# An adaLN block kernel with its prologue reordered and the hidden activations turned in two halves

### Which function is being tuned?

```python
mod = (_silu(L0_c) @ L0_wmod).reshape(L0_c.shape[0], 6, 1, -1)      # c: (2, 512), wmod: (512, 3072)
sa, ca, ga, sb, cb, gb = (mod[:, n] for n in range(6))
ga = (2 * (ga >= 0) - 1) * jnp.maximum(jnp.abs(ga), 0.25)            # gb likewise
h = _layernorm(x) * (1 + ca) + sa
# attention: xn = h / |h| * sqrt(512) * gamma;  q, kv, a = split(xn @ W_qkva.T);  a = sigmoid(a)
# y = scan over rows of y[t] = a[t] * y[t-1] + kv[t];  result q * y
x = x + ga * attention(h)
h = _layernorm(x) * (1 + cb) + sb
# ffn: fp4_linear quantises both operands in blocks of 16 (width 1408)
# hid = silu(fp4_linear(h, w_gate)) * fp4_linear(h, w_up);  result fp4_linear(hid, w_down)
x = x + gb * ffn(h)
```

### Which lines change?

- SyncE loads in another order: modulation part 1 goes ahead of group 0 of x, group 1 of x comes before the turning of group 0, and the whole copies of w_gate, w_up and w_down, which ScalarE issued, are issued by SyncE.
- The modulation rows of batch 0 are computed first, those of batch 1 after six of the twelve weight turns.
- VectorE alone applies (1 + ca) and sa to group 0; before, GpSimd did two of the four tiles.
- The gate ga is computed as one row per batch (4 steps of 512 columns) and turned by 4 small transposes; before, 16 steps computed it as columns.
- In groups 0, 1 and 3 some of VectorE's steps change places. The loads of groups 2 and 6 of x change places.
- In the FFN the hidden activations are turned by two DMAs for each tile, the high half as soon as it is there, and the down product goes through all high halves first and through the low halves after them.

```diff
@@ SyncE, prologue
-                sp.dma_start(xs[0], x_group[0]).then_inc(xs_loaded[0], 16)
-                for part in (1, 0):
-                    load_modulation(part)
+                load_modulation(1)
+                sp.dma_start(xs[0], x_group[0]).then_inc(xs_loaded[0], 16)
+                load_modulation(0)
                 for part in (2, 1, 0):
                     sp.dma_start(wq_nat[part], w_qkva_part[part]).then_inc(wq_loaded[part], 16)
                 load_modulation(2)
+                sp.dma_start(xs[1], x_group[1]).then_inc(xs_loaded[1], 16)
                 for j in range(NJ):
                     (turn of u, tile j)
-                sp.dma_start(xs[1], x_group[1]).then_inc(xs_loaded[1], 16)
+                load_maximum(raw_gate, w_gate, 0)
                 for part in (4, 3, 5):
                     load_modulation(part)
+                sp.wait_ge(ssq_ready, NJ)
+                sp.dma_start(xs[0], x_group[2]).then_inc(xs_loaded[0], 16)
+                sp.wait_ge(wq_turned, NWQ)
+                sp.wait_ge(max_ready, 4)
+                load_maximum(raw_up, w_up, 1)
+                for half, raw in enumerate(raw_down):
+                    load_maximum(raw, w_down[half * D // 2:(half + 1) * D // 2], 2)
@@ SyncE, FFN
                 def turn_h(i, p):
-                    sp.wait_ge(h_lo_ready, i + 1)
-                    sp.nop(nofuse=True)
                     wait(sp, down_ready, i - 1)
                     sp.nop(nofuse=True)
-                    sp.dma_start(hT[p].rearrange("p h k t -> p (h k) t"), h_half[p].rearrange("p h d -> p (h d)"),
-                                 transpose=True).then_inc(hT_loaded[p], 16)
+                    for half, done, loaded in ((0, h_hi_ready, hT_hi_loaded[p]), (1, h_lo_ready, hT_lo_loaded[p])):
+                        sp.wait_ge(done, i + 1)
+                        sp.nop(nofuse=True)
+                        sp.dma_start(hT[p][:, half], h_half[p][:, half], transpose=True).then_inc(loaded, 16)
@@ ScalarE, prologue
+                copy_mix_row(0)
                 apply(0, 0)
-                for n in (0, 2, 1, 3):
-                    copy_mix_row(n)
+                copy_mix_row(1)
                 squares(0, 0)
+                copy_mix_row(2)
                 u_hi(0, 0)
+                copy_mix_row(3)
                 act.wait_ge(gamma_scaled, 1)
                 (12 x high part of the weights; after the fifth: copy_ga_row())
-                load_maximum(raw_gate, w_gate, 0)
                 decays(0, 0)
-                load_maximum(raw_up, w_up, 1)
-                for half, raw in enumerate(raw_down):
-                    load_maximum(raw, w_down[half * D // 2:(half + 1) * D // 2], 2)
@@ TensorE, prologue
-                for n, (part, b) in enumerate(((1, 0), (1, 1), (0, 0), (0, 1))):
-                    mix_row(n, part, b)
+                mix_row(0)
+                mix_row(1)
                 for n in range(4):
                     turn_wq(n)
-                pe.wait_ge(mix_row_copied, 4)
-                for n in range(4, 7):
+                pe.wait_ge(mix_row_copied, 2)
+                for n in range(4, 6):
                     turn_wq(n)
+                mix_row(2)
+                mix_row(3)
+                pe.wait_ge(mix_row_copied, 3)
                 (turn_maximum, spread_maximum)
                 pe.wait_ge(wmod_loaded[2], 16)
-                pe.wait_ge(max_copied, 1)
-                for m in range(CH):
-                    for k in range(KD):
-                        last = pe.matmul(bank[3][:, 2 * P + m * B:2 * P + (m + 1) * B], wmod_part(2)[:, k, m * P:(m + 1) * P],
-                                         silu_c[:, k, :], start=(k == 0), stop=(k == KD - 1))
-                last.then_inc(ga_turned, 1)
-                for n in range(7, 10):
+                pe.wait_ge(mix_row_copied, 4)
+                for k in range(KD):
+                    last = pe.matmul(bank[2][0:B, :], silu_c[:, k, :], wmod_part(2)[:, k, :],
+                                     start=(k == 0), stop=(k == KD - 1))
+                last.then_inc(ga_row_ready, 1)
+                for n in range(6, 9):
                     turn_wq(n)
@@ TensorE, FFN
                     for k in range(KF):
-                        for half, wt in ((0, wd_hi), (0, wd_lo), (1, wd_hi)):
+                        for wt in (wd_hi, wd_lo):            (high half of h)
+                    wait(pe, hT_lo_loaded[p], 8 * (i - p) + 16)
+                    for k in range(KF):                      (low half of h, wd_hi)
@@ VectorE, prologue
+                part_maximum(0, 2)
                 dve.wait_ge(mix_row_copied, 2)
-                for n, j in enumerate((1, 3)):
+                for j in range(NJ):
                     (u * one_ca, u + sa)
-                for n, part in enumerate((2, 1, 0)):
-                    (maximum of |wq_nat[part]|)
+                part_maximum(1, 1)
+                part_maximum(2, 0)
+                u_lo(0, 0, (0,))
                 diagonal(bank[3], max_turned, max_diagonal)
-                u_lo(0, 0, (0, 1))
+                u_lo(0, 0, (1,))
@@ VectorE, groups
                     if i == 0:
                         mix(0, 0, 0, 0, True)
+                        weight_max(0, raw_gate)
                         mix(0, 0, 0, 1, True)
-                        for n in range(NROW):
-                            copy_row(n)
-                        weight_max(0, raw_gate)
+                        copy_row(0)
+                        copy_row(1)
                         u_lo(1, 1)
+                        copy_row(2)
+                        weight_max(1, raw_up)
                         mix(0, 0, 0, 2, True)
-                        weight_max(1, raw_up)
...
-                    weights(1)
                     if i == 1:
                         diagonal(t_bank[0], wmax_turned, wmax_diagonal)
+                    weights(1)
```

More of the change, by code:

```diff
@@ L205, in adaln_block_kernel @@
         vec_turned = sem("vec_turned")
+        ga_row_ready, ga_row_copied = sem("ga_row_ready"), sem("ga_row_copied")
         ga_turned, setup_step = sem("ga_turned"), sem("setup_step")
@@ L239, in adaln_block_kernel @@
         WQ_TILES = [(part, k) for part in (2, 1, 0) for k in range(KD)]
-        WQ_BANKS = [bank[n] for n in (5, 6, 7, 4, 1, 0, 2, 5, 6, 7, 1, 0)]
-        WQ_AFTER = (0, 0, 0, 0, 0, 0, 0, 1, 2, 3, 5, 6)
+        WQ_BANKS = [bank[n] for n in (5, 6, 7, 4, 1, 0, 5, 6, 7, 1, 0, 6)]
+        WQ_AFTER = (0, 0, 0, 0, 0, 0, 1, 2, 3, 5, 6, 8)
+        MIX_ROWS = ((1, 0, one_ca, 1.0, bank[0]), (0, 0, sa, 0.0, bank[1]), (1, 1, one_ca, 1.0, bank[3]),
+                    (0, 1, sa, 0.0, bank[2]))
         NWQ = len(WQ_TILES)
@@ L255, in spread_row @@
             eng.dma_start(ROWS[n][1][:, :, :], mod_dram[n].unsqueeze(0).broadcast_to([P, B, D])).then_inc(loaded, 16)
+        ga_row = mod_row(2)
         def wait_uT(eng, i):
@@ L326, in adaln_block_kernel @@
         xT_loaded = [sem(f"xT_loaded{p}") for p in range(2)]
-        hT_loaded = [sem(f"hT_loaded{p}") for p in range(2)]
+        hT_hi_loaded, hT_lo_loaded = ([sem(f"hT_{n}_loaded{p}") for p in range(2)] for n in ("hi", "lo"))
         last_hi_loaded, last_lo_loaded, last_x2_ready = sem("last_hi_loaded"), sem("last_lo_loaded"), sem("last_x2_ready")
@@ L349, in _, with load_maximum @@
                 sp.dma_start(vec_rows[B * KD:NV, :], gamma.rearrange("(k p) -> k p", p=P)).then_inc(c_loaded, 16)
-                sp.dma_start(xs[0], x_group[0]).then_inc(xs_loaded[0], 16)
                 w_mod_part = w_mod.rearrange("(k p) (n m) -> n p k m", p=P, n=6)
+                w_gate_tile = w_gate.rearrange("(n p) k -> n p k", p=P)
+                w_up_tile = w_up.rearrange("(n p) k -> n p k", p=P)
+                w_down_tile = w_down.rearrange("(n p) k -> n p k", p=P)
                 def load_modulation(part):
                     sp.dma_start(wmod_part(part), w_mod_part[part]).then_inc(wmod_loaded[part], 16)
-                for part in (1, 0):
-                    load_modulation(part)
+                def load_maximum(raw, src, w):
+                    sp.dma_start(raw.rearrange("p (n k) -> p n k", k=src.shape[1]),
+                                 src.rearrange("(n p) k -> p n k", p=P)).then_inc(raw_loaded[w], 16)
+                load_modulation(1)
+                sp.dma_start(xs[0], x_group[0]).then_inc(xs_loaded[0], 16)
+                load_modulation(0)
                 w_qkva_part = w_qkva.rearrange("(s n p) k -> s p n k", p=P, s=3)
@@ L361, in _ @@
                 load_modulation(2)
-                w_gate_tile = w_gate.rearrange("(n p) k -> n p k", p=P)
-                w_up_tile = w_up.rearrange("(n p) k -> n p k", p=P)
-                w_down_tile = w_down.rearrange("(n p) k -> n p k", p=P)
+                sp.dma_start(xs[1], x_group[1]).then_inc(xs_loaded[1], 16)
                 for j in range(NJ):
@@ L406, in ffn_rows, with load_group @@
                         spread_row(sp, n, ffn_rows_loaded)
```

(98 more changed lines are left out.)

3 lines of the change are left out of this document (removed).

### What did one profiled run look like?

How to read it: one execution, slowest core, us unless ns; L and a number is a source line. 1 busy time by engine, 2 the same in 40 slices (tenths; PEclk the granted TensorE clock), 3 DMA queues, 4 the chain that set the end, 5 groups by cost and what they waited for, 6 DMA issues and landing times.

```text
span 1998.3 us, 27056 instructions
## 1 busy us (share of the span) xinstructions
PE 1950.1 (98%) x9423; PEld 937.8 (47%) x9423; DVE 1710.9 (86%) x2102; ACT 631.8 (32%) x884; POOL 1206.8 (60%) x1076
## 2 busy tenths in 40 slices
PE   6899899999999999999999999999999999999998
PEld 4344444444444444444444444444444444444443
DVE  5677678777878999999999999999999999999985
ACT  3233344333323332332332332332332332332321
POOL 2254464646444776776776776776776776776731
PEclk8999999999999999999999999999999999999999
DMA  6856567575643333333333334334334334334332
GB/s 201 286 171 174 127 171 181 145 176 156 164 120 95 81 72 85 92 71 86 91 71 86 91 71 88 90 72 88 90 71 88 89 71 89 88 71 90 82 67 70
DMA packets 419235, 218.21 MB, mean 109 GB/s; under 512 B 357842, under 2 KB 357854, under 8 KB 419172
## 3 DMA queue, kind: packets, MB, share of 16 engines
q1 hardware_dynamic: 415780, 208.74, 42.7%
q10 hardware_dynamic: 3392, 8.65, 1.1%
HBM read 95.43 MB, written 33.57 MB: 65 GB/s over the span
## 4 chain that ended last, share of the span: by engine, by line
PE 80%; DVE 8%; POOL 4%; issue 2%; DMA 2%; ACT 2%; SPq 1%; ACTq 1%; DVEq 0%; POOLq 0%
PE bank L1017 42%; PE bank L1038 21%; PE bank L937 15%; POOL arena L537 1%; POOL arena L539 1%; DMA arena<-arena 1%; DVE arena L1110 1%; PE bank L962 1%; SPq L380 1%; ACTq L724 1%; PE bank L878 1%; DVE arena L1234 1%; DVE small L1188 0%; DVE arena L1396 0%; DVE bn L1099 0%
## 5 line engine op out<-in xcount | busy, mean ns | idle before, releaser
L1017 PE MATMUL bank<-wgu_hi,arena 128*128 128x512 f16 (+1 forms) x3072 | 870.5, 362 | 2.0 <-DVE arena L1343 2.0
L1017 PE MATMUL bank<-wgu_lo,arena 128*128 128x512 f16 (+1 forms) x1536 | 555.8, 362 | 0.0
L937 PE MATMUL bank<-arena,wq_hi 128*128 128x512 f16 x1536 | 461.3, 382 | 9.9 <-DMA arena<-arena 9.9
L1017 PEld LDWEIGHTS bank<-wgu_hi,arena 128*128 128x128 f16 x3072 | 300.9, 98 | 310.9 <-issue 4.0
L1038 PE MATMUL bank<-wd_hi,arena 128*128 128x512 f16 x1386 | 423.6, 380 | 2.6 <-DMA arena<-arena 2.4
L937 PE MATMUL bank<-arena,wq_lo 128*128 128x512 f16 x768 | 292.9, 381 | 0.0
L1038 PE MATMUL bank<-wd_lo,arena 128*128 128x512 f16 x693 | 263.3, 380 | 0.0
L937 PEld LDWEIGHTS bank<-arena,wq_hi 128*128 128x128 f16 x1536 | 150.7, 99 | 188.1 <-DMA arena<-arena 12.4
L1017 PEld LDWEIGHTS bank<-wgu_lo,arena 128*128 128x128 f16 x1536 | 150.4, 98 | 154.0 <-issue 0.6
L1038 PEld LDWEIGHTS bank<-wd_hi,arena 128*128 128x128 f16 x1386 | 135.9, 98 | 167.9 <-DMA arena<-arena 3.4
L1343 DVE SCALAR_TENSOR_TENSOR arena<-bank,small,arena 128x512 f32<-128x512 f32 (+1 forms) x192 | 134.4, 701 | 93.2 <-PE bank L1017 87.3
(11 more groups left out here) (157 smaller groups left out, 2663.9 us busy)
## 6 DMA issues: line engine op xcount, KB each, us to landing
arena<-in_L_attn_x_dram SPq DMA_DIRECT2D x32, 1024.0 KB, 5.5
arena<-x_scratch SPq DMA_DIRECT2D x128, 256.0 KB, 3.2
x_scratch<-arena SPq DMA_DIRECT2D x16, 1024.0 KB, 4.3
out_dram<-arena SPq DMA_DIRECT2D x64, 256.0 KB, 3.1
arena<-in_L_wmod_dram SPq DMA_DIRECT2D x6, 1024.0 KB, 10.2
arena<-arena SPq DMA_TRANSPOSE x195, 3.5
wgu_hi<-in_L_ffn_w_gate_dram ACTq DMA_DIRECT2D x1, 2816.0 KB, 16.9
wgu_lo<-in_L_ffn_w_up_dram ACTq DMA_DIRECT2D x1, 2816.0 KB, 23.8
```

The costliest lines, as they stand in the source:

```text
L937: last = pe.matmul(dst[m % 2][:, :].rearrange("p (j t) -> p j t", j=NJ), w[:, k, at], uT[p][:, half, :, k, :], start=(n == 0), stop=(n == ...
L1017: last = pe.matmul(dst[n][:, 0:w], xT[p][:, half, k, :], wt[:, k, cut], start=(m == 0), stop=(m == 3 * KD - 1))
```

### What were the times without the change?

| stretch, us | PE busy, us | DVE busy, us | granted PE clock |
|---|---|---|---|
| 0 to 10 | 0.25 | 3.76 | 1.00 |
| 20 to 30 | 8.79 | 6.97 | 1.00 |
| 30 to 40 | 3.14 | 9.32 | 0.70 |
| 40 to 50 | 10.00 | 7.09 | 0.62 |
| 60 to 70 | 10.00 | 0.00 | 1.00 |
| 80 to 100 | 15.32 | 19.74 | 0.91 |
| 100 to 130 | 26.39 | 23.89 | 0.94 |
| 200 to 400 | 193.89 | 150.47 | 0.98 |
| whole span | 1950.1 | 1710.9 | |

### Did it help?

The kernel now needs 1.4% less time.

The changed kernel takes 1972.76 us (median of 4 runs, 1972.12 to 1975.0) against 2001.32 us before (4 runs of the same comparison, 1999.38 to 2002.9): a ratio of 0.986, 95% interval 0.9843 to 0.9877. That is 28.6 us less, where 15 were forecast. The profiled execution took 1973.16 us, its span is 1971.4 us, 26.9 us under the span before.

A forecast was written before the change was run, and what follows sets the result against it. TensorE was taken to bound the kernel, busy 1950.1 of 1998.3 us. Gains of 9 (first attention product), 5 (waits after it) and 1 us (turned activations) sum to 15 us: from 2002.4 to 1987 us, 1980 to 1995 in 8 of 10 cases.

The forecast's parts named there:

- the head start: End of the prologue: the first attention product begins at about 38 us instead of 47.4, 9 us won.
- another 1 us: TensorE's waits for turned activations, 9.9 us in all: another 1 us of them should go.
- The halves of h can give 2 us at most: FFN, hidden activations turned in halves: 2 us won at most, as TensorE is busy 1381 of 1390 us there.
- The feared cost of 0.3 us for each tile: FFN: 63 more DMA transposes or VectorE's later low half lose 19 us, giving about 2007 us; slower: 0.04.
- About 5 of these 8 us should go, the rest stays: TensorE's losses between 80 and 100 us (4.7 us) and waiting for the weight bound (3.6 us): about 5 us won.
- The gate's steps and the clock: 3 us more: Prologue: the gate's 6.96 us become four steps of about 3.5 us and the clock falls less, 3 us won.

### Why was the prediction right in direction and half the size?

**The main cause.** The forecast was 1987 us (1980 to 1995), the measured time is 1972.76 us: 28.6 us gained instead of 15. The change takes away lost time of TensorE up to the first FFN tiles: it begins the attention products 11.4 us earlier, waits 12.5 us instead of 21.4 between them and the last tiles, and loses 3.4 us instead of 10.2 to half clock there. The three parts were measured one by one: with the old way to the first product put back alone the kernel took 1982.07 us (9.3 us more); with ScalarE issuing the whole weight copies again 1981.94 us (9.2 us more), and with VectorE's old order in groups 0 and 1 1982.71 us (9.9 us more), which are two conditions of one gain, as with either of them missing waits of 5.5 to 6.8 us and a fall of the clock come back between 60 and 130 us; with the hidden activations turned in one piece 1978.76 us (6.0 us more). The parts sum to some 25 us (9.3 + about 10 + 6.0). In the sum of the prediction they stood as 9, 5 and nothing, with another 1 us for the later groups: the head start was sized rightly, the second at half of what it was worth, and the third, with a bound of 2 us, was left out. The remaining 3 us come from no run; each part may be about 1 us larger, since the changed kernel was not run again beside them.

**The step that failed most: a wait was priced at its own length.** The prediction added the waits up (4.7 us and 3.6 us) and, without giving a reason, put the clock behind every wait after the prologue at nothing. In the kernel before, each of the six waits of 2.0 us and more between the first product and the last tiles was followed by a stretch of half clock (1.2 instead of 2.4 GHz), the mean granted clock of the 10 us around it being 0.83, so 1.7 us more each, 10.2 us in all; in the changed kernel 3.4 us. That is 6.8 us of the gain, half of the 13.6 us by which the forecast fell short: 3.4 us behind the two waits between 60 and 130 us, 3.4 us behind two waits of the first FFN tiles. The Trainium skill, on the page "TensorE: Matmul & The Clock Gate", section "Part 1: The HAM clock gate", says that a TensorE left idle goes back to half rate. The trace of the kernel before agrees for all six of these waits, but that of the changed kernel not for every one: waits of 2.6 us ending at 287 us and 2.0 us ending at 621 us left the clock at 1.00.

**"The halves of h can give 2 us at most" was wrong; they gave 6.** It was read from the whole stretch: TensorE busy 1381 of 1390 us after 600 us. Of these 9 us 4.4 are the last wait and 2.0 a wait ahead of a gate product, so little over 2 us are left for a wait ahead of a down product. The step overlooks that such a wait costs twice. Turned in one piece, the activations come late in the first tiles after the attention part (VectorE, which prepares them, is busy 9.85 of the 10 us around the longer wait); the waits there are 1.8 and 2.4 us and the clock falls once (before: one wait of 2.35 us, and falls behind this wait and behind one of 2.0 us that ended 29 us ahead of it). The FFN part shrinks from 1357.3 to 1351.1 us in the profiles, and goes back to 1357.2 with the halves undone. The feared cost of 0.3 us for each tile, from 63 more DMA transposes, is not there: with the activations turned in one piece the FFN part took 6 us more, not 19 us less.

**"About 5 of these 8 us should go, the rest stays" was too low.** All of them went: TensorE is busy for the whole 70 us between 60 and 130 us (61.05 us before), and 3.4 us of clock came with it. The reason given was that VectorE has the same work in a shorter time. It has, but it had been idle while ScalarE stood: from 60 to 70 us it had nothing to do at all. The maximum over w_gate now begins at 48.4 us instead of 81.5. What the prediction did get right is the pair of causes, the stop of ScalarE in its issues and the late diagonal. What it did not see is that their removals do not add: with either one missing the kernel takes 9 to 10 us more, and the whole stretch had gained 11.8 us. And the longer of the two waits that come back with VectorE's old order, 4.3 us, stands behind the maximum over w_gate, whose place the prediction did not price.

**The head start was right in kind, 11.4 us instead of 9.** VectorE's eight passes took 0.69 us each as forecast and were done at 23.3 us. The rows were copied at 17.8 us (18.5 forecast), and the last maximum ended at 27.7 us (29). In the other direction, the gate's row took 5.1 us instead of 3.5, since the clock was at half for part of it (0.72 from 29 to 35 us). VectorE's four passes before stood beside GpSimd's: the first, which began 0.05 us ahead of GpSimd's, took 0.69 us, the other three 1.64 to 1.76 us. The Trainium skill, "SBUF — State Buffer", section "SBUF: two separate sides", says that VectorE and GpSimd share a pair of ports, and that when a VectorE instruction with two SBUF inputs meets a GpSimd one that reads SBUF, whichever starts first holds the pair for the whole instruction. The trace agrees: 0.69 us alone or first, 1.64 us and more otherwise, in instructions that read two SBUF tiles.

**"The gate's steps and the clock: 3 us more" was right at the start and worth nothing at the end.** With the gate as columns the first product began 3.1 us later, at half clock until 41.6 us, and the kernel took 1973.73 us, the same within its range. TensorE then ran into shorter waits and, in the one trace, into no fall of the clock before the last tiles. In another run with the same prologue the clock did not fall at all and the gate's row took 3.59 us, as forecast, and the first product began at 36.2 us all the same, since the turned activations landed only then. Of the whole head start of 11.1 us, 9.3 arrive.

**"Another 1 us" in the later groups did not come.** From group 2 to the FFN part the changed kernel loses 3.6 us of its lead (23.2 to 19.6); 2.9 us of that are longer waits for turned activations, the most of them at 179, 287, 517 and 554 us. It is likely, though not shown alone, that TensorE here runs up to the pace of the chain of VectorE, GpSimd, ScalarE and DMA that prepares a group: with the old start, 11.1 us later, the waits after the first product were 2.2 us shorter.

What stays open: why 9 of the 25 waits of 2.0 to 3.1 us between the first product and the last tiles of the eight traces leave the clock alone; how much of the 6 us comes from the order of the down product alone; what the kernel takes with both ScalarE's issues and VectorE's old order; and what VectorE's changed order in group 3 and the exchanged loads of groups 2 and 6 are worth. None of these was tried.

### What carries over to other kernels?

Price a wait of a full-speed TensorE from the trace, with the granted clock of the microseconds behind it: here a wait of 2.0 us cost 3.7 us in the kernel before. Look at single waits and at the first tiles of a stage, not at a stage's mean busy share. Keep long DMA issues off an engine with compute work behind them, and put the other engines' off-path work where they idle; when two such edits feed the same wait, test each by taking it out alone, since each may be worth the whole.

### What did the runs show of the hardware that was not expected?

- TensorE stayed at or fell to half clock while it was busy: 32 matmuls of 128x2 in a row ran at a granted clock of 0.50 for 7.0 us, busy 6.96 of them, one every 0.21 us; behind 5.6 us of transposes at clock 1.00 and three short waits (2.8 us together) they began 0.11 us apart and the clock fell within them.
- The same prologue, with waits of nearly the same lengths, ran through a stretch of half clock in one execution (0.72 from 29 to 35 us) and at 1.00 in another.
- The issue of a DMA held its engine for up to 10.2 us (1.4 MB, when loads of some 11 MB had been issued since 43 us, by SyncE and ScalarE together); ScalarE's other work stood still for 14 us before and for 13.2 us when its loads were put back. On SyncE the same issue took 7.14 us, and the next DMA that SyncE had to issue came 8 us after the last of these loads.
- Turning a tile's hidden activations by two DMAs instead of one cost no measurable time over 63 tiles: the FFN part took 1351.1 us with two and 1357.2 us with one.
